# Routing in a macaron block: gates read from PSUM, two products moved to GpSimd, new instruction orders

### Which function is being tuned?

```python
def _L0_ffn_ref(x, W_gate, W1, b1, W2, b2):
    gate = jnp.einsum('bsd,de->bse', x, W_gate)
    kth = jax.lax.top_k(gate, K)[0][..., -1:]                       # K = 2, E = 8
    mask = jax.nn.softmax(jnp.where(gate >= kth, gate, -jnp.inf), axis=-1)
    h = jax.nn.relu(jnp.einsum('bsd,edh->bseh', x, W1) + b1)
    y = jnp.einsum('bseh,ehd->bsed', h, W2) + b2
    return (y * mask[..., None]).mean(axis=-2)

x = x + 0.5 * _L0_ffn_ref(_layernorm(x), ...)
x = x + _L0_attn_ref(_layernorm(x), ...)    # in_proj, causal conv, silu, dt/b/c, scan over T, gate, out_proj
x = x + 0.5 * _L0_ffn_ref(_layernorm(x), ...)
```

### Which lines change?

The copy `gate` in SBUF goes: Max8, shift and comparison read `side_ps` itself, so the bank is released after the comparison and no longer after the copy. The product of `gexp` with `gkeep` and the product of `gexp` with `grec` move from VectorE to GpSimd, as the new steps `keep` and `weights`, with a semaphore `f_weighed`. The factor `FFN_SCALE` moves from the mask product into ScalarE's copy of the transposed mask. All five order strings are new.

```diff
             if st == "gate":
-                return f_route, 8 * n + 1
+                return f_route, 5 * n + 3
@@ pool
+                if st == "keep":
+                    pool.wait_ge(f_route, 5 * n + 3)
+                    pool.wait_ge(f_exp, n + 1)
+                    nc.gpsimd.tensor_tensor(gexp[:, :, :], gexp[:, :, :], gkeep[:, :, :], ALU.mult).then_inc(f_weighed, 1)
+                if st == "weights":
+                    pool.wait_ge(f_route, 5 * n + 5)
+                    each = grec[:, :].unsqueeze(2).to_broadcast([P, TT, E])
+                    nc.gpsimd.tensor_tensor(mask[:, :, :], gexp[:, :, :], each, ALU.mult).then_inc(f_weighed, 1)
@@ act
-                    nc.scalar.copy(maskT[:, :], side_ps[0:E, :]).then_inc(f_mcopied, 1)
+                    nc.scalar.activation(maskT[:, :], side_ps[0:E, :], ACT.Copy, scale=FFN_SCALE).then_inc(f_mcopied, 1)
@@ pe, mask
-                    pe.wait_ge(f_route, 8 * n + 8)
+                    pe.wait_ge(f_weighed, 2 * n + 2)
@@ dve
                 if st == "route":
-                    q = 8 * n
+                    q = 5 * n
+                    gate = side_ps[:, 0:TT * E].rearrange("p (t e) -> p t e", e=E)
                     dve.wait_ge(f_gated, n + 1)
-                    nc.vector.tensor_copy(gate[:, :, :], side_ps[:, 0:TT * E].rearrange("p (t e) -> p t e", e=E))\
-                        .then_inc(f_route, 1)
-                    dve.wait_ge(f_route, q + 1)
+                    if n > 0:
+                        dve.wait_ge(f_weighed, 2 * n)
...
                 if st == "weigh":
-                    q = 8 * n
-                    dve.wait_ge(f_route, q + 4)
-                    dve.wait_ge(f_exp, n + 1)
-                    nc.vector.tensor_tensor(gexp[:, :, :], gexp[:, :, :], gkeep[:, :, :], ALU.mult).then_inc(f_route, 1)
-                    dve.wait_ge(f_route, q + 5)
+                    q = 5 * n
+                    dve.wait_ge(f_weighed, 2 * n + 1)
                     nc.vector.tensor_reduce(gsum[:, :], gexp[:, :, :], AX.X, ALU.add).then_inc(f_route, 1)
-                    dve.wait_ge(f_route, q + 6)
+                    dve.wait_ge(f_route, q + 4)
                     nc.vector.reciprocal(grec[:, :], gsum[:, :]).then_inc(f_route, 1)
-                    dve.wait_ge(f_route, q + 7)
-                    nc.vector.scalar_tensor_tensor(out=mask[:, :, :], in0=gexp[:, :, :], scalar=FFN_SCALE,
-                                                   in1=grec[:, :].unsqueeze(2).to_broadcast([P, TT, E]),
-                                                   op0=ALU.mult, op1=ALU.mult).then_inc(f_route, 1)
@@ orders, the first line of two of the five strings
             pool="""
-                aaagggbgcccgdcadcccddgcgcddcbdcgcdcdddcccgddccdfgdcegdccadcbddcccddcccggdddcdcdccgddccdgfdebcdcccddg
+                aklaggklgabklgcccdgccadcdgdccgcddbccdcdddccdcckdggdccdcflddcecdggccdadbcddccccgdklddgcgdcdccddccgdcf
             dve="""
-                bacdaaaebcfdebafffaaafffhfgicfjkdkkkkkefblmffnpqopnoqfnpoqfnopqnopqnfopfqnopnqogpinqfcpoqfnopjqnpqok
+                bacaaadaaebfffcdhaafefffbfgicfjdkkkkkkefflmbpnoqfnopqnpofqnopnqfpqofpnoqfnopqgcinopnfqojpqnopnfkqkop
```

More of the change, by code:

```diff
@@ L65, in macaron_kernel @@
         f_xlo = sb("f_xlo", [P, 2, T], f32r)
-        gate = sb("gate", [P, TT, E])
         top = sb("top", [P, TT, 8])
@@ L133, in macaron_kernel @@
         f_turned, f_copied, f_hi, f_lo = sem("f_turned"), sem("f_copied"), sem("f_hi"), sem("f_lo")
-        f_gated, f_route, f_exp = sem("f_gated"), sem("f_route"), sem("f_exp")
+        f_gated, f_route, f_exp, f_weighed = sem("f_gated"), sem("f_route"), sem("f_exp"), sem("f_weighed")
         f_mturned, f_mcopied = sem("f_mturned"), sem("f_mcopied")
@@ L163, in macaron_kernel @@
             sp=dict(a="mask_out", b="mask_in", c="bc_out", d="b_in", e="c_in", f="store"),
-            pool=dict(a="norm", b="mnorm", c="inject", g="pair", d="sum", e="gather", f="join"),
+            pool=dict(a="norm", b="mnorm", k="keep", l="weights", c="inject", g="pair", d="sum", e="gather", f="join"),
             act=dict(a="w1_high", b="xcopy", c="vec", d="gexp", e="maskT", f="relu", g="mixer_weights", h="m_xhi", i="evac",
@@ L173, in macaron_kernel @@
             sp="""
-                abbbbabbbcdeddebadedeebddbbdeecbeddaebbbeeedddedeebddacdeeebdbddbbeeddeeddeecdabedebedbbdeeddedaebde
-                bbbabbbfffbf""",
+                abbbbabbcddedebbabeedbddebddeeecdbddedeeeabbddeedbbeedcdadeebddebedbbeeddecddeabdebebbddededeedabbed
+                ebbabbbfbfff""",
             pool="""
-                aaagggbgcccgdcadcccddgcgcddcbdcgcdcdddcccgddccdfgdcegdccadcbddcccddcccggdddcdcdccgddccdgfdebcdcccddg
-                gcaddcccdddcccddccgdgdcdccdfcddcegdccaddccgddgcdcgcdcdcccddgcddgdfaggggg""",
+                aklaggklgabklgcccdgccadcdgdccgcddbccdcdddccdcckdggdccdcflddcecdggccdadbcddccccgdklddgcgdcdccddccgdcf
@@ L179, in macaron_kernel @@
+                cddebccgddacdccddgcddcckgdcclddgcdcdccdfcddegccdcaddccdggkdlcdcgccddccgddccddgdfgaklgggg""",
             act="""
[L180 to L183, removed]
@@ L184, in macaron_kernel @@
-                frsfffrdsffesrffrffsffrsfffrsfffrsfffrsffrffsrfffsffffffffbfffdffeffffffffffffffffffffffffffff""",
+                abcaaaaafffdfeffffffaaffgbfffffffffffffdffffffffebffffhffijijiiffkkflldmffnnfooppfffrfsffefrqfsffrsf
+                frffsrffsfsfrffrsfffbrfsffrffhsfrisffrjifjfsfirifsfkkllfrmsfnfsrdnosoppffrsfffrsffqrfsffrffsfrfesffr
+                ffsrfffrfsrfbsfffrshfffsrdijsffrfijifrfsfikffkellrmsnrsfnofsofrppffsfrfffsfrsfrffqsffrfsffrsfrfsffhi
+                fjirsfjrffifsfrifrsfbffrsffffrkkllsdrmffsnrsffnrfoosefrfsppffrsffffsqfrfsfrfsffrfsfrfrsffffrffsrffsb
@@ L185, in macaron_kernel @@
+                fsfrfsrdfffesffrsfffrfsfrffsrfffsffrsffrfsfrfffsfrffffffffbfffdfffefffffffffffffffffffffffffff""",
             pe="""
[L186 to L189, removed]
+                abeeceeedeeeaeeeeeeeeceeeeeeefeeefdeeeeeeeefafeeeegechhehheeeiejjeefedeeeeeeeeeeeeeeefeeaeefeefeeeee
@@ L190, in macaron_kernel @@
+                geeheheeeheheceeijejeeffeeeeeeeeeeedeeekeeeffeeeeeaecegeeeheeheehehefeedeijejeefeeeeeeeffeeeeeeeeeke
+                geehheheeeheeefaeeeeeefeceijejeedeefefeeeeeeeeeeeeeeekefeeeeeeaeeeceeffedeeeeeefeeeeeeeeeeeefeeeeeee
+                efkeeeeaeeceeedeeffeeeeeeeeeeeeeefeeeeeeeeeeefeeeff""",
             dve="""
-                bacdaaaebcfdebafffaaafffhfgicfjkdkkkkkefblmffnpqopnoqfnpoqfnopqnopqnfopfqnopnqogpinqfcpoqfnopjqnpqok
-                pfkqkkkkndopqnopqnfopelmfnqofpqnopnqopnoqffnpoqrbgnopnqifcopnqdpoqjffpqnopnoqfnpoqnpqokekkkkknopfqnp
@@ L193, in macaron_kernel @@
-                qopnqofpfnqolmnpqofnopqnpoqgfinfpqorbjnpofqnpoqfkknopnqofpnqkkopqnpqcofknkopqdnpoqfnpoqenopqnopfqnlo
-                pnqmpoqgfnpfoqnopqnpofqnofpqnporqbnofpqnpocqnfpodqenpqoffnopnqopgqnpofqnfopqnpoqfnpoqnfopqnfopqtsfrb
-                cfdfegffffffffg""")
+                bacaaadaaebfffcdhaafefffbfgicfjdkkkkkkefflmbpnoqfnopqnpofqnopnqfpqofpnoqfnopqgcinopnfqojpqnopfnkqkop
+                kkqkknfodpqnpqopqfpnolmqnpofqenopqnfofpnoqpqnopnrqfobpngoqifnopnqcopqdffpnqjopqnofpqnokkkkeknkpoqffn
@@ L198, in steps @@
+                poqnpqopnqolmpnqoffpnqogpqnfopqnifopqnporqnofjpbqknopkqnofpnqofnopqnpckokkqknfdofpnqoepqnpoqfnopqnpg
+                oqlmnpqfopfqnopqnopqfnopnoqfrnopbnqfopqnpqfcopqnodpeqnoffpqnopqnpogqfnofpqnopqfnopnqfopnqofpqnostfrb
+                fcdefgffffffffg""")
         def steps(engine):
@@ L424, in _ @@
                 if st == "gexp":
-                    act.wait_ge(f_route, 8 * n + 3)
+                    act.wait_ge(f_route, 5 * n + 3)
                     nc.scalar.activation(gexp[:, :, :], gshift[:, :, :], ACT.Exp).then_inc(f_exp, 1)
@@ L679, in _ @@
                     ins.then_inc(f_route, 1)
-                    dve.wait_ge(f_route, q + 2)
+                    dve.wait_ge(f_route, q + 1)
                     nc.vector.tensor_tensor(gshift[:, :, :], gate[:, :, :], per_token(top, 0), ALU.subtract).then_inc(f_route, 1)
@@ L683, in _ @@
                 if st == "weigh":
-                    q = 8 * n
+                    q = 5 * n
+                    dve.wait_ge(f_weighed, 2 * n + 1)
+                    nc.vector.tensor_reduce(gsum[:, :], gexp[:, :, :], AX.X, ALU.add).then_inc(f_route, 1)
                     dve.wait_ge(f_route, q + 4)
-                    dve.wait_ge(f_exp, n + 1)
-                    nc.vector.tensor_tensor(gexp[:, :, :], gexp[:, :, :], gkeep[:, :, :], ALU.mult).then_inc(f_route, 1)
-                    dve.wait_ge(f_route, q + 5)
-                    nc.vector.tensor_reduce(gsum[:, :], gexp[:, :, :], AX.X, ALU.add).then_inc(f_route, 1)
-                    dve.wait_ge(f_route, q + 6)
                     nc.vector.reciprocal(grec[:, :], gsum[:, :]).then_inc(f_route, 1)
-                    dve.wait_ge(f_route, q + 7)
-                    nc.vector.scalar_tensor_tensor(out=mask[:, :, :], in0=gexp[:, :, :], scalar=FFN_SCALE,
```

(2 more changed lines are left out.)

### What did one profiled run look like?

How to read it: one execution, slowest core, us unless ns; L and a number is a source line. 1 busy time by engine, 2 the same in 40 slices (tenths; PEclk the granted TensorE clock), 3 DMA queues, 4 the chain that set the end, 5 groups by cost and what they waited for, 6 DMA issues and landing times.

```text
span 517.6 us, 5949 instructions
## 1 busy us (share of the span) xinstructions
PE 480.1 (93%) x1705; PEld 292.6 (57%) x1705; DVE 363.4 (70%) x606; ACT 337.1 (65%) x532; POOL 306.2 (59%) x250
## 2 busy tenths in 40 slices
PE   2999999999999899999999979847999999999996
PEld 1666666466665466656456645324566666666563
DVE  2343134289999798999999999899998999531111
ACT  3454346986769976688986757756766666444432
POOL 2222020079993789996879977565999987330000
PEclk9999999999999799999999999979999999999999
DMA  7840030458996987689896578959888999007000
GB/s 229 228 155 2 0 124 0 136 196 236 268 232 118 242 233 221 180 173 259 193 248 257 136 162 174 225 126 245 194 219 222 260 257 188 0 0 225 0 0 23
DMA packets 33085, 85.23 MB, mean 165 GB/s; under 512 B 4134, under 2 KB 12764, under 8 KB 33052
## 3 DMA queue, kind: packets, MB, share of 16 engines
q1 hardware_dynamic: 25564, 57.58, 35.0%
q0 software_dynamic: 7488, 27.27, 28.3%
HBM read 56.13 MB, written 1.44 MB: 111 GB/s over the span
## 4 chain that ended last, share of the span: by engine, by line
PE 62%; issue 9%; DVE 9%; DMA 7%; POOL 6%; ACT 5%; DVEq 0%; POOLq 0%; ACTq 0%
PE ye_ps L559 30%; PE z_ps L548 25%; DMA y_odd<-read 4%; DVE d_ps L738 3%; DMA u<-read 3%; POOL inject L375 2%; DVE read L751 2%; PE yt_ps L573 2%; ACT d_ps L498 1%; DVE gexp L687 1%; ACT hid L437 1%; POOL u L393 1%; PE side_ps L527 1%; PE side_ps L596 1%; PE side_ps L515 1%
## 5 line engine op out<-in xcount | busy, mean ns | idle before, releaser
L559 PE MATMUL ye_ps<-hid,w 128*128 128x512 f32 x512 | 263.7, 597 | 1.1 <-DVE y_part L703 1.1
L437 ACT ACTIVATE hid<-z_ps,vec_cols 128x512 f32<-128x512 f32 x256 | 171.3, 682 | 99.6 <-PE z_ps L548 98.5
L548 PE MATMUL z_ps<-f_xhi,w_hi 128*128 128x512 f32 x256 | 180.2, 704 | 9.4 <-ACT hid L437 8.7
L375 POOL TENSOR_TENSOR inject<-dtu,b_bc 128x1024 f32<-128x1024 f32 x64 | 164.6, 2678 | 18.1 <-DVE dtu L733 11.9
L738 DVE TENSOR_TENSOR_SCAN d_ps<-d_ps,inject 128x512 f32<-128x512 f32 x128 | 153.4, 1220 | 12.6 <-ACT d_ps L498 8.8
L498 ACT ACTIVATE d_ps<-xpad,a_neg 128x512 f32<-128x512 f32 x128 | 86.9, 688 | 45.8 <-DVE read L751 42.2
L559 PEld LDWEIGHTS ye_ps<-hid,w 128*128 128x128 f32 x512 | 97.0, 190 | 25.1 <-ACT hid L437 1.5
L548 PE MATMUL z_ps<-f_xhi,w_lo 128*128 128x512 f32 x256 | 102.6, 401 | 0.0
L548 PE MATMUL z_ps<-f_xlo,w_hi 128*128 128x512 f32 x256 | 102.2, 399 | 0.1
L703 DVE SCALAR_TENSOR_TENSOR y_part<-ye_ps,vec_cols,mask_bc 128x512 f32<-128x512 f32 x64 | 47.1, 740 | 68.5 <-PE ye_ps L559 59.1
L360 POOL TENSOR_TENSOR y_part<-y_part 128x512 f32<-128x512 f32 x30 | 44.0, 1497 | 79.0 <-DVE y_part L703 78.9
(11 more groups left out here) (103 smaller groups left out, 342.8 us busy)
## 6 DMA issues: line engine op xcount, KB each, us to landing
mask_bc<-mask_dram SPq DMA_DIRECT2D x32, 512.0 KB, 6.8
b_bc<-bc_dram SPq DMA_DIRECT2D x32, 512.0 KB, 5.3
c_bc<-bc_dram SPq DMA_DIRECT2D x32, 512.0 KB, 6.1
u<-read POOLq DMA_DIRECT2D x28, 512.0 KB, 6.3
y_odd<-read POOLq DMA_DIRECT2D x24, 512.0 KB, 6.4
w<-in_L_ffn_W_dram SPq DMA_DIRECT2D x4, 512.0 KB, 7.1
b_bc<-in_L_ffn_W_dram SPq DMA_DIRECT2D x6, 256.0 KB, 6.1
xres<-in_L_attn_x_dram SPq DMA_DIRECT2D x4, 256.0 KB, 5.5
```

Of the source, the lines that this page charges most:

```text
L375: nc.gpsimd.tensor_tensor(inject[:, n % NINJ, :, :], dtu[:, m % 2, :, :], bcast, ALU.mult).then_inc(m_inject, 1)
L437: nc.scalar.activation(hid[:, n % NHB, :], z_ps[n % 2][:, :], ACT.Relu, bias=vec_cols[:, i:i + 1]).then_inc(f_relu, 1)
L548: mm = nc.tensor.matmul(z_ps[n % 2][:, :], w[:, i // HT, cols], v[:, g % 2, :], start=(k == 0), stop=(k == 2))
L559: nc.tensor.matmul(ye_ps[e % 2][:, :], w2[:, e % E, ht, :], hid[:, v % NHB, :], start=(ht == 0), stop=(ht == HT - 1)).then_inc(f_down, 1)
```

### How fast was the old version?

| what | value |
|---|---|
| median of 3 runs | 517.68 us |
| profiled execution, its own time / span | 519.45 us / 517.6 us |
| TensorE busy | 480.1 us (93%) |
| VectorE busy | 363.4 us (70%) |
| ScalarE busy | 337.1 us (65%) |
| GpSimd busy | 306.2 us (59%) |
| mean granted TensorE clock | 0.987 |

### What did the forecast say?

From about 130 to 390 us VectorE and TensorE limit together, outside TensorE alone; 5 us (collision), 1 (short operations) and 2.5 (taps), less 2 to 3 (GpSimd, hand-overs), take about 6 off 517.7: 512.0 us, range 503 to 521.

### Did it help?

Slower: a run takes 1.6% more time than it did.

The changed kernel takes 528.09 us (median of 4 runs, 524.02 to 529.79) against 518.53 us (4 runs) for the kernel before: ratio 1.0156, 95% interval 1.0106 to 1.0206. It is slower by about 9.5 us; 512 us and "faster" were forecast.

A forecast was written before the change was run, and what follows sets the result against it.

The forecast's parts named there:

- the 23 us in which TensorE was idle there: From about 130 to 390 us: TensorE's open time while VectorE also limits; the change can win only part of it.
- The collision of the routing product: VectorE's gexp product took 5.31 us instead of 0.19 beside a GpSimd inject of 3.30 us; removing it gains 5 us.
- The prediction's own sum for the routing: The forecast's terms without the taps: 5 us off for the collision, 1 for short operations, 2 to 3 added for GpSimd and hand-overs.
- its term for the taps: VectorE's taps and dt operations are stretched by 8 us; new orders avoiding a third win back 2 to 3, counted as 2.5.
- GpSimd's products and the hand-overs: Two added GpSimd products per pass, and hand-overs between VectorE and GpSimd behind injects, cost 2 to 3 us together.
- The estimate of 0.35 us for a product: Each of the two GpSimd products added per routing pass takes 0.35 us, 2 us in the stretch from 130 to 390 us.
- The prediction's way to a slower kernel: GpSimd's row waits and reordered rows starve TensorE 2 to 3 us more in each of three passes: about 523 us; slower 0.20.
- Injects that queue behind products which wait for the reciprocal: In GpSimd's row products wait for grec or gexp, injects queue behind them, scans follow late; part of the 523 us case.
- "Reordered rows" in which TensorE starves: With the reordered rows TensorE starves 2 to 3 us more in each of three passes; part of the 523 us case.
- the term for the new orders: If the new orders avoid a third of the 8 us stretch of VectorE's taps and dt operations, 2 to 3 us return.

### Why was the prediction wrong: the new order of the rows, not the routing, sets the time?

**The main cause.** The change makes two kinds of difference: another routing, and other orders in all five engines. With the routing alone the kernel took 513.63 us (0.9899 of before, 0.9843 to 0.9956), with the orders alone 531.15 us (1.023, 1.0177 to 1.0284). The loss of 1.56% is the orders' loss less the routing's gain. The orders do two things to VectorE's row. They place convolution taps behind a step that releases GpSimd's next instructions (a read at 163 us, the routing's reciprocal at 252 us), and a tap with both tensors in SBUF then ends only after GpSimd's next two large instructions: 5.9 us instead of 0.75 at 164 us, beside two injects, and 4.9 us at 254 us, beside a pair sum and an inject. And they let VectorE wait 11.4 us in the mixers for the landings of summing transfers (the DMAs that add up the products of the states), where it waited 0.4 before. Moving the taps at these two places, nothing else, brought 528.09 us back to 518.74 us. A fourth buffer for the state products brought it to 517.17 us; it took away nearly all of these waits and the long tap at 164 us with them. That buffer gained nothing in the kernel before (519.39 against 519.73 us). Which of the five strings brings the loss in, beyond VectorE's, was not separated.

**What bounds the kernel.** The prediction said that in the mixers VectorE and TensorE limit together, and that the 23 us in which TensorE was idle there were all there was to win. The place was right: from 110 to 450 us TensorE got through 1086 matmuls instead of 1126, and 272 instead of 229 were left for the time after; one 6.21 us wait of TensorE followed a single long tap. The measure was not: over the whole kernel TensorE's idle time grew only from 37.5 to 40.5 us, and its busy time from 480.1 to 485.5 us for the same 1705 matmuls. A loss can show as longer busy time, so the idle sum is no bound for it.

**The collision of the routing product.** The prediction took 5 us off for the product that lasted 5.31 us beside an inject. This step was right in kind and size: on GpSimd no such product exists for VectorE, and the routing alone saved 4.9 to 5.4 us (518.53 or 518.99 less 513.63). The prediction's own sum for the routing, without its term for the taps, gives 514.2 us (5 and 1 us off, 2.5 us added); measured were 513.63 us.

**GpSimd's products and the hand-overs.** The estimate of 0.35 us for a product was near: 252 to 584 ns, median 254, for the first of the two. The 20.0 us that VectorE waited for such a product over the whole kernel cost little, since none of them lies between 110 and 450 us (the longest, 11.0 us, ends at 56 us, where VectorE has little to do). The prediction's way to a slower kernel had two parts. Injects that queue behind products which wait for the reciprocal did not come to any size: GpSimd waited 3.8 us for a reciprocal once, just ahead of the tap at 254 us, and the routing alone is faster in spite of such waits. "Reordered rows" in which TensorE starves was the right direction, but for another reason than the products in GpSimd's row. Its price does not come out as written either: 2 to 3 us more in each of three passes on 517.7 us is 524 to 527 us and not 523, and the stated range ended at 521, below this case of its own.

**The step that failed.** It is the term for the new orders. The prediction said that "if the new orders avoid a third" of the stretched taps, 2 to 3 us more come back, and it took 2.5 us off for that; that other orders could make new collisions and waits stood in its sum at nothing. In truth the 24 taps went from 22.8 us to 29.1 us, the reads' waits for landings from 0.4 to 11.4 us, and the orders alone were worth about +12 us. The rows of the kernel before could not give that size, but they showed how thin the margin was. One routing product there took 5.31 us, and one tap 6.02 us (the second of the two in the first line), each beside GpSimd instructions that followed one another without a break:

```profile
296.24 6.79 DVE L721 SCALAR_TENSOR_TENSOR conv<-xpad,conv_sb,conv 128x512 f32<-128x512 f32 x2
...
296.80 3.34 POOL L360 TENSOR_TENSOR y_part<-y_part 128x512 f32<-128x512 f32 x2
...
299.34 3.14 POOL L375 TENSOR_TENSOR inject<-dtu,b_bc 128x1024 f32<-128x1024 f32 x1
```

A change that re-deals all five rows draws such cases anew, and it should have widened the range upwards and lowered the chance of a gain from 0.60. The forecast of 512 us was, but for 1.6 us, that of the routing alone.

**Two losses, one end.** VectorE's row between the first and the last scan was 10.0 us longer than before (343.7 against 333.7 us), and the growth of its waits for transfers is 11.0 us, so a reader of these sums alone would blame the transfers for all. But with the taps moved the same stretch falls by 9.9 us while the waits stay at 11.7 us: the kernel before had itself 13.2 us in which operations took longer than usual beside GpSimd, and either mend, the moved taps or the fourth buffer, brings the changed kernel level with it. With both mends the kernel took 517.31 us, 2.2% less than the changed kernel, against 1.6% for the taps and 1.8% for the buffer; the intervals overlap, so a gain of both over one is not shown. In the one trace of both mends VectorE's row is 17.6 us shorter and the span 15.6 us, but that was the fastest of ten executions.

**Clock.** The changed kernel's profiled execution had a mean granted clock of 0.977 against 0.987, and part of its longer time goes with that. TensorE ran at the lower of its two levels, 1.2 GHz, for 24.1 us in all; in the kernel before it was 13.8 us, and with the taps moved 7.2 us. One such stretch, from 266.3 to 273.1 us, has no counterpart in the kernel before, and is shorter with the taps moved (257.1 to 260.6 us). It came behind the long tap of 254 us: TensorE had been busy for 7.88 of the 12.30 us up to it. In it 11 matmuls kept TensorE busy for all 6.80 us, and in the 6.90 us behind it 23 matmuls took 6.27 us. So the order in time is tap, idle TensorE, lower clock; that the tap caused the lower clock is likely and not shown. The clock doesn't make the whole loss. The execution of the changed kernel at 0.987 took 524.02 us, those of the kernel before at 0.987 took 517.97 to 519.45 us; at 0.977 to 0.981 it was 527.76 and 528.42 us against 516.67 to 521.65 us. How the 9.5 us divide between the waits and the clock was not separated. The clock adds to the scatter too: the changed kernel took 529.79 us at 0.967.

**Two inputs in SBUF.** The shift of the gates took up to 4383 ns out of SBUF and 191 to 193 ns out of PSUM in the same orders, and 120 reads with one operand in PSUM stayed between 660 and 694 ns beside the same injects. The Trainium skill, page "SBUF — State Buffer", section "Who interferes with whom", says that a VectorE instruction with two SBUF inputs contends with a GpSimd instruction that reads SBUF, and that one with at most one SBUF input, outside the two-port modes, does not. The traces agree with both halves, by these numbers.

### What carries over to other kernels?

A change that comes with newly made orders is two changes: price them apart, and if there is a chip, run each alone. Before an order is trusted, list VectorE's instructions with two SBUF inputs and look at what GpSimd starts when the step just ahead of them is done; a read or scan that releases two GpSimd instructions belongs behind such a step, not before it, as the two moved places of this kernel show (528.09 to 518.74 us). When a row becomes later by one loss, look whether a second one (here a landing that pushes a tap behind the injects) is only its follower, by taking away each alone and then both.

### What was new in the hardware's behaviour?

- In these traces a VectorE instruction with two SBUF inputs that met GpSimd at work was not let in between two large GpSimd instructions without a break. The tap that began at 164.51 us was there before the injects began (164.91 and 167.23 us) and ended 0.6 us after the second (170.45 against 169.89 us). The Trainium skill, page "SBUF — State Buffer", section "SBUF: two separate sides", says that whichever starts first gets the shared pair for the whole instruction. Here the tap's record starts ahead of both injects, though behind a transfer's issue on GpSimd (164.34 us, 0.86 us long), and it still ends after both; GpSimd's records are rough, so whether the issue is what kept it out was not shown.
- A summing transfer within SBUF of 512 KB landed in 4.4 us with no other transfer under way (issued at 381.84 us), and in 11.1 and 12.9 us when five transfers of that size were issued within 1.7 us. In the mixers of the changed kernel 17 of 52 took 9 us or more, in the kernel before 10.
- Four buffers instead of three cost nothing and gained nothing where the landings were in time, and gained 1.8% where they were late.
